# Decay exponents of a scan in four buffers of 4 positions in place of two of 8, with 256 columns of d in a tile

## The edit

A block is now 4 positions and there are four buffers of a. A tile of the exponent chain covers 4 positions, 2 batches and 256 of d, so a block has two tiles, and there are still 512 tiles of the same size. TensorE makes one with eight matmuls of 256 columns in place of four of 512. In the steady state tile q is multiplied at position 2q - 13 and exponentiated at 2q - 12, and first used at position 2q (even q) or 2q - 2 (odd q); dexp stays eight tiles ahead of VectorE, and waits as before for the tile four back. Since a tile of p_ps now holds d in another order, u and y are put in that order and back by the access patterns of their transposes and copies. The last weights go into the a buffers by quarters, as these come free.

```diff
@@ -15,9 +15,14 @@
 NV = 4
 G = 4
 GP = P // G
-BS = 8
+BS = 4
+PAIR = 2
+COLS = BATCH * BS * GP
 BLOCKS = SEQ // BS
+TILES_P = KB // PAIR * BLOCKS
 PER_CHUNK = TB // BS
+A_RING = 4
+CS = 8
 WIN = 2 * GP
 WINDOWS = SEQ // WIN
 H_RING = 6
...
@@ -30,12 +35,18 @@
 SLOTS = 2
 HB_RING = 4
 TILES_14 = 3
-TILES_IN_A = 8
-
-
-P_SLOT = {2: 1, 5: 2, 8: 3}
-EXP_SLOT = {0: 0, 3: 1, 6: 2, 9: 3}
-
+TILES_IN_A = 16
+
+
+def exp_slot(q):
+
+
+    return max(4 * q - 8 * (A_RING - 1), 2 * (q - 2))
+
+
+EXP_AT = {exp_slot(q): q for q in range(2, TILES_P)}
+P_AT = {exp_slot(q) - (2 if exp_slot(q) > 2 * (q - 2) else 0): q for q in range(2, TILES_P)}
+DEXP_AHEAD = 8
 
 EMPTIED_BY = {"ms": "root", "sel": "gate", "xp": "xpc", "dtp": "pre", "ut": "utc", "yt": "ymc", "outp": "ln1",
               "vt": "vtc", "gu": "act", "down": "dnc", "back": "ln2"}
...
@@ -195,11 +206,11 @@
         dt = [sb(f"dt{i}", [P, KB, TC]) for i in range(2)]
         BCt = [sb(f"BCt{i}", [P, 2, TC]) for i in range(2)]
 
-        dexp = sb("dexp", [P, E_RING, BATCH * BS, GP])
-        a = [sb(f"a{i}", [P, BATCH, BS, D]) for i in range(2)]
+        dexp = sb("dexp", [P, E_RING, PAIR * BATCH, BS, GP])
+        a = sb("a", [P, A_RING, BATCH, BS, D])
         u_bc = sb("u_bc", [P, U_RING, BATCH * D])
         h = sb("h", [P, H_RING, BATCH * D])
-        cz = sb("cz", [P, GP * (CZ_RING * BATCH * BS + 1)])
+        cz = sb("cz", [P, GP * (CZ_RING * BATCH * CS + 1)])
 
         U = sb("U", [P, KB, TC])
         pre = sb("pre", [P, 2, TC])
...
@@ -457,29 +468,29 @@
                                 ).then_inc(s_spread, 1)
             e.wait_ge(s_spread, 3)
 
-            def diagonals(k, blk):
-
-                q = KB * blk + k
+            def diagonals(q):
+
+                blk, half_d = q // 2, q % 2
+                c, first = blk // PER_CHUNK, BS * (blk % PER_CHUNK)
                 if blk % PER_CHUNK == 0:
-                    e.wait_ge(s_dt, 2 * (blk // PER_CHUNK) + k // 2 + 1)
+                    e.wait_ge(s_dt, 2 * c + half_d + 1)
                 if q >= E_RING:
                     e.wait_ge(s_p, q - E_RING + 1)
-                first = BS * (blk % PER_CHUNK)
-                steps = dt[blk // PER_CHUNK % 2][:, k, :].rearrange("p (b t) -> p b t", b=BATCH)[:, :, first:first + BS]
-                shape = [P, BATCH, BS, GP]
-                e.tensor_tensor(dexp[:, q % E_RING, :, :].rearrange("p (b t) j -> p b t j", b=BATCH),
+                by_step = dt[c % 2][:, PAIR * half_d:PAIR * (half_d + 1), :].rearrange("p k (b t) -> p (k b) t", b=BATCH)
+                shape = [P, PAIR * BATCH, BS, GP]
+                e.tensor_tensor(dexp[:, q % E_RING, :, :, :],
                                 spread[:, :].unsqueeze(1).unsqueeze(1).to_broadcast(shape),
-                                steps.unsqueeze(3).to_broadcast(shape), ALU.mult).then_inc(s_dexp, 1)
-
-            for blk in range(2):
-                for k in range(KB):
-                    diagonals(k, blk)
+                                by_step[:, :, first:first + BS].unsqueeze(3).to_broadcast(shape), ALU.mult
+                                ).then_inc(s_dexp, 1)
+
+            for q in range(DEXP_AHEAD):
+                diagonals(q)
             for t in range(SEQ):
-                c, blk, s = t // TB, t // BS, t % BS
-                if s % 2 == 0:
-                    if blk + 2 < BLOCKS:
+                c = t // TB
+                if t % 2 == 0:
+                    if t // 2 + DEXP_AHEAD < TILES_P:
                         e.wait_ge(s_m, BATCH * (t + 1))
-                        diagonals(s // 2, blk + 2)
+                        diagonals(t // 2 + DEXP_AHEAD)
                 else:
                     for slot in range(SLOTS * (t % TB - 1), SLOTS * (t % TB + 1)):
                         for stage, x, j in plans[c].get(slot, ()):
...
@@ -508,11 +519,11 @@
             for t in range(SEQ):
                 c, blk, s, tl = t // TB, t // BS, t % BS, t % TB
                 if s == 0:
-                    e.wait_ge(s_exp, KB * (blk + 1))
+                    e.wait_ge(s_exp, 2 * (blk + 1))
                 for b in range(BATCH):
                     if t:
                         e.wait_ge(s_h, BATCH * (t - 1) + b + 1)
-                    e.tensor_tensor(m_ps[:, b, :], a[blk % 2][:, b, s, :],
+                    e.tensor_tensor(m_ps[:, b, :], a[:, blk % A_RING, b, s, :],
                                     h[:, (t - 1) % H_RING, b * D:(b + 1) * D], ALU.mult).then_inc(s_m, 1)
                 e.wait_ge(d_u[t % U_RING], 16 * (t // U_RING + 1))
                 if t >= H_RING:
...
@@ -716,30 +725,35 @@
...
-            def exponents(blk, k, src):
-                e.wait_ge(s_p, KB * blk + k + 1)
-                if blk >= 2:
-                    e.wait_ge(s_m, BATCH * BS * (blk - 1))
-                dst = a[blk % 2][:, :, :, k * P:(k + 1) * P].rearrange("p b t (g j) -> p g (b t) j", g=G)
-                e.activation(dst, src.rearrange("p g (r j) -> p g r j", j=GP), ACT.Exp, scale=-1.0
-                             ).then_inc(s_exp, 1)
+            def exponents(q, src):
+                blk = q // 2
+                e.wait_ge(s_p, q + 1)
+                if blk >= A_RING:
+                    e.wait_ge(s_m, BATCH * BS * (blk - A_RING + 1))
+                dst = a[:, blk % A_RING, :, :, q % 2 * PAIR * P:(q % 2 + 1) * PAIR * P]
+                e.activation(dst.rearrange("p b t (x j) -> p x (b t) j", j=GP),
+                             src.rearrange("p g (i r j) -> p (g i) r j", i=PAIR, j=GP), ACT.Exp, scale=-1.0).then_inc(s_exp, 1)
 
             def window(w):
                 e.wait_ge(s_y, WIN * (w + 1))
                 if w >= 2:
                     e.wait_ge(s_ya, w - 1)
-                e.activation(y_sb[:, w % 2, :], y_ps, ACT.Copy).then_inc(s_ycp, 1)
+                for half_d in range(2):
+                    part = slice(half_d * PAIR * P, (half_d + 1) * PAIR * P)
+                    last = e.activation(y_sb[:, w % 2, part].rearrange("p (i g j) -> p g i j", i=PAIR, g=G),
+                                        y_ps[:, part].rearrange("p (g i j) -> p g i j", i=PAIR, g=G), ACT.Copy)
+                last.then_inc(s_ycp, 1)
 
             log_table()
             for slot in sorted(plans[-1]):
...
@@ -751,20 +765,22 @@
             e.wait_ge(s_zero, 1)
             columns(0)
             columns(1)
-            for k in range(KB):
-                exponents(0, k, (p_ps, banks[:, G:, :])[k % 2])
+            for q in range(2):
+                exponents(q, (p_ps, banks[:, G:, :])[q])
             for t in range(SEQ):
-                c, blk, s = t // TB, t // BS, t % BS
+                c = t // TB
                 if t >= WIN and t % WIN == 2:
                     window(t // WIN - 1)
-                if s == 5 and blk + 2 < BLOCKS:
-                    columns(blk + 2)
-                if t == SEQ - BS + 2:
-                    for j in range(TILES_IN_A):
-                        behind(LAST + 1, "tile", j)
+                if t % CS == 5 and t // CS + 2 < SEQ // CS:
+                    columns(t // CS + 2)
+                if t % BS == 1 and t > SEQ - BS * A_RING + BS:
+
+                    gone = t // BS - (BLOCKS - A_RING) - 1
+                    for j in range(TILES_IN_A // A_RING):
+                        behind(LAST + 1, "tile", gone * (TILES_IN_A // A_RING) + j)
                 for i in range(SLOTS):
-                    if SLOTS * s + i in EXP_SLOT and blk + 1 < BLOCKS:
-                        exponents(blk + 1, EXP_SLOT[SLOTS * s + i], p_ps)
+                    if SLOTS * t + i in EXP_AT:
+                        exponents(EXP_AT[SLOTS * t + i], p_ps)
                     for stage, x, j in plans[c].get(SLOTS * (t % TB) + i, ()):
                         behind(x, stage, j)
                         before(x, stage, j)
...
@@ -827,9 +843,10 @@
                     if x == 0 and j == 0:
                         e.wait_ge(s_ident, 2)
                     e.wait_ge(s_u, 2 * (x + 1))
+                    by_group = dst.rearrange("p (h g i j) -> p h i g j", h=2, g=G, i=PAIR)
                     for k in range(KB):
-                        last = e.matmul(dst[:, k * P:(k + 1) * P], U[:, k, j * TB:(j + 1) * TB], ident[:, :], start=True,
-                                        stop=True)
+                        last = e.matmul(by_group[:, k // PAIR, k % PAIR, :, :], U[:, k, j * TB:(j + 1) * TB], ident[:, :],
+                                        start=True, stop=True)
                     last.then_inc(s_ut, 1)
 
             def behind(x, stage, j):
...
@@ -899,26 +916,27 @@
                                         stop=k == KB - 1)
                     last.then_inc(s_back, 1)
 
-            def exponents(blk, k, dst):
-
-                q = KB * blk + k
+            def exponents(q, dst):
+
                 if q >= 2:
-                    e.wait_ge(s_exp, q - (1 if blk == 0 else 0))
+                    e.wait_ge(s_exp, q if q > 2 else 1)
```

(71 more changed lines are left out.)

## The computation

```python
xn = x * rsqrt(mean(x * x) + 1e-6) * norm_w
xn = xn * sigmoid((xn @ select_proj_w.T + select_proj_b) * select_gate)
delta, B, C = split(xn @ x_proj_w.T)
delta = softplus(delta @ dt_proj_w.T + dt_proj_b)
A = -exp(A_log)
for t in range(1024):                                   # h: (2, 512, 128)
    h = exp(delta[:, t, :, None] * A) * h + (delta * xn)[:, t, :, None] * B[:, t, None, :]
    y[:, t] = einsum("bdn,bn->bd", h, C[:, t])
x = layernorm(x + (y + x * D_param) @ out_proj_w.T)
out = layernorm(x + (silu(x @ w_gate.T) * (x @ w_up.T)) @ w_down.T)
```

## Baseline

| | |
|---|---|
| median of 3 runs | 2888.61 us (2886.74 to 2890.89) |
| the profiled execution, its own time | 2883.55 us |
| its span | 2881.5 us |
| VectorE busy | 2733.6 us, 95% |
| TensorE busy (matmul) | 2363.4 us, 82% |
| ScalarE busy | 1535.4 us, 53% |
| GpSimd busy | 896.0 us, 31% |
| mean granted clock of TensorE, share of full speed | 0.923 |
| first product of the scan (line 515) starts | 64.8 us |
| last pair of updates of the scan (line 525) starts | 2804.3 us |
| one product of line 515: shortest, median, longest | 679, 684, 1779 ns |
| one exponential of line 735: median | 1877 ns |

### One profiled run, no edit

The page is one execution under the profiler, slowest core; times in us unless marked ns, Lnnn a source line. Parts: engine busy times, 40 slices in busy tenths (PEclk is TensorE's granted clock), DMA queues, the critical chain, the costliest instruction groups (busy, mean ns, idle before and its releaser), DMA issues.

```text
span 2881.5 us, 38600 instructions
## 1 busy us (share of the span) xinstructions
PE 2363.4 (82%) x12928; PEld 1088.3 (38%) x12928; DVE 2733.6 (95%) x4134; ACT 1535.4 (53%) x1941; POOL 896.0 (31%) x765
## 2 busy tenths in 40 slices
PE   5776677889788987889888897888978888898887
PEld 3211123444234433344334442344423443344457
DVE  2999999999999999999999999999999999999890
ACT  5553346555556456554555546556465545644643
POOL 2232232442334323343223423244232442333220
PEclk8988999999889988899889998899978999999998
DMA  3656665777657775677756786567765777778693
GB/s 120 209 211 214 217 229 207 256 250 261 230 205 247 261 269 193 218 254 260 259 185 232 253 275 233 196 241 249 265 232 197 246 257 261 241 262 285 210 333 121
DMA packets 192432, 673.11 MB, mean 234 GB/s; under 512 B 20976, under 2 KB 26096, under 8 KB 192240
## 3 DMA queue, kind: packets, MB, share of 16 engines
q1 hardware_dynamic: 152304, 544.81, 54.5%
q10 hardware_dynamic: 39936, 125.85, 12.7%
HBM read 662.18 MB, written 8.39 MB: 233 GB/s over the span
## 4 chain that ended last, share of the span: by engine, by line
PE 41%; DVE 30%; ACT 16%; issue 13%; DMA 0%; ACTq 0%; POOL 0%; DVEq 0%; POOLq 0%
DVE h L525 18%; PE banks L780 12%; DVE banks L515 11%; PE banks L910 11%; PE banks L924 8%; ACT a L735 8%; PE banks L888 6%; ACT L535 2%; PE banks L858 1%; PE banks L854 1%; ACT v L630 1%; ACT gated L632 1%; PE banks L831 1%; ACT v L626 0%; ACT L703 0%
## 5 line engine op out<-in xcount | busy, mean ns | idle before, releaser
L735 ACT ACTIVATE a<-banks 128x2048 f32<-128x2048 f32 x512 | 960.5, 1877 | 1025.7 <-PE banks L910 967.3
L515 DVE TENSOR_TENSOR banks<-a,h 128x512 f32<-128x512 f32 x2048 | 1451.1, 749 | 36.6 <-ACT a L735 36.3
L525 DVE SCALAR_TENSOR_TENSOR h<-u_bc,BCt,banks 128x512 f32<-128x512 f32 x2048 | 1423.9, 732 | 0.0
L470 POOL TENSOR_TENSOR dexp<-spread,dt 128x512 f32<-128x512 f32 x512 | 577.5, 1128 | 1658.5 <-DVE banks L515 877.3
L910 PE MATMUL banks<-dexp,A 32*128 32x512 f32 x4096 | 641.1, 698 | 251.8 <-ACT a L735 248.6
L924 PE MATMUL banks<-h,cz 128*32 128x512 f32 x4096 | 683.6, 665 | 82.5 <-DVE h L525 57.5
L780 PE MATMUL banks<-vT,w_ring 128*128 128x256 f32 x1792 | 453.4, 400 | 60.5 <-ACT up L705 59.9
L780 PEld LDWEIGHTS banks<-vT,w_ring 128*128 128x128 f32 x1792 | 333.1, 195 | 272.8 <-ACT up L705 116.4
L910 PEld LDWEIGHTS banks<-dexp,A 32*128 32x128 f32 x4096 | 171.9, 197 | 591.9 <-ACT a L735 454.4
L924 PEld LDWEIGHTS banks<-h,cz 128*32 128x32 f32 x4096 | 103.1, 113 | 489.6 <-issue 437.1
L888 PE MATMUL banks<-gated,w_ring 128*128 128x256 f32 x896 | 219.0, 391 | 6.3 <-ACT w_dt L680 2.5
(11 more groups left out here) (134 smaller groups left out, 1161.7 us busy)
## 6 DMA issues: line engine op xcount, KB each, us to landing
u_bc<-u_scratch SPq DMA_DIRECT2D x1024, 512.0 KB, 4.6
w_ring<-in_gu_w ACTq DMA_DIRECT2D x112, 512.0 KB, 5.4
w_ring<-in_down_w ACTq DMA_DIRECT2D x56, 512.0 KB, 5.2
a<-in_gu_w ACTq DMA_DIRECT2D x16, 512.0 KB, 7.8
U<-in_xT ACTq DMA_DIRECT2D x8, 512.0 KB, 5.1
u_scratch<-t_both ACTq DMA_DIRECT2D x16, 256.0 KB, 4.7
a<-in_down_w ACTq DMA_DIRECT2D x8, 512.0 KB, 4.3
x_tok<-in_x_rows SPq DMA_DIRECT2D x15, 256.0 KB, 5.8
```

The source lines that it names most:

```text
L470: e.tensor_tensor(dexp[:, q % E_RING, :, :].rearrange("p (b t) j -> p b t j", b=BATCH), spread[:, :].unsqueeze(1).unsqueeze(1).to_broadcas ...
L515: e.tensor_tensor(m_ps[:, b, :], a[blk % 2][:, b, s, :], h[:, (t - 1) % H_RING, b * D:(b + 1) * D], ALU.mult).then_inc(s_m, 1)
L525: e.scalar_tensor_tensor(h[:, t % H_RING, part], u_bc[:, t % U_RING, part], BCt[c % 2][:, 0, b * TB + tl:b * TB + tl + 1], m_ps[:, b, :], ...
L735: e.activation(dst, src.rearrange("p g (r j) -> p g r j", j=GP), ACT.Exp, scale=-1.0).then_inc(s_exp, 1)
```

## A guess before measuring

The prediction took VectorE to bound the scan; keeping 100 of 133 us of stretched products and 30 of 36 us of waits for exponents gave 2888.6 - 130 = about 2758 us, with a range of 2708 to 2830.

## On the chip

New time over old: 0.9526, so faster.

The kernel takes 2753.23 us (median of 4 runs, 2745.6 to 2759.74) where the kernel before takes 2889.75 us: a ratio of 0.9526, 95% interval 0.9494 to 0.9557. The forecast was 2758 us, with a range of 2708 to 2830.

A forecast was written before the change was run, and what follows sets the result against it.

The forecast's parts named there:

- What bounds the kernel: VectorE's scan: nearly never idle from 64.8 us on, with 133 us of products stretched by dexps of GpSimd.
- Why that time comes back: VectorE's products: nearly every dexp should be released by VectorE and hide beside the updates; 100 of 133 us kept.
- the slack: GpSimd's dexps: the tile needed is multiplied at t - 5, where before it came half a step to two steps ahead.
- The waits for exponents: VectorE's 36.3 us of waiting: exponents ready some ten positions ahead, so most goes; 30 of the 36 kept.
- the 4 us foreseen: Start of the kernel: two exponentials needed in place of four, 2 x 1.88 = 4 us less.
- More and smaller matmuls: TensorE: 4,096 more matmuls and weight loads, 0.1 to 0.3 us more a tile, 50 to 150 us in all.
- The way to a slower kernel: TensorE: each of sixteen instructions costs as much as one of eight, 2.3 us a tile, about 2960 us; slower 0.07.
- TensorE's share of 87%: TensorE is busy 82%; a shorter scan makes that 87%, before the added matmuls and weight loads.
- Lose nothing elsewhere: Rest of the kernel: no time lost outside the products and the waits for exponents.
- the sum of 130 us: Total gain on VectorE: 100 of 133 us of products and 30 of 36 us of waits, nothing lost elsewhere.

## Afterwards

### Why the prediction was right in its number and wrong in one of its steps

The main cause of the measured gain of 136.5 us is that the new schedule spaces the tiles of exponents evenly, which the forecast did not name: that spacing alone, put into the kernel before, brought 121.5 us. So the forecast of 2758 us beside the measured 2753.2 us owes a part to luck.

**What bounds the kernel: right.** The forecast said that VectorE bounds the scan, and that 133 us of its time are products stretched by GpSimd's dexps that start at the wrong moment. The products shrank by 124.7 us, from 749 to 690 ns in the mean. One run of the new kernel that only started each dexp 0.7 us later took 2940.7 us in place of 2753.2, with the products 0.41 us longer for each of 499 dexps. A dexp that starts right behind the two products, and so with the two updates, costs nothing that can be seen: in the new kernel VectorE's products release 495 of 512, and a product takes 690 ns in the mean where the median before was 684. One that reached 0.55 us into the pair of products made it 0.41 us longer, and one that lay in it with all its 1.05 us made it 0.87 us longer (2.15 us for 1.28). Not every late dexp costs VectorE, though: in the trace of the kernel before about 120 of the 205 dexps that TensorE released overlap a stretched pair, and some 70 of the 205 are themselves slowed, to up to 2.3 us in place of 1.05. The Trainium skill, SBUF — State Buffer, section "Who interferes with whom", says that a VectorE instruction with two SBUF inputs contends with a GpSimd instruction that reads SBUF, while one with at most one SBUF input (outside the 2-port modes) does not. The traces agree: the products read a and h from SBUF and are stretched, the updates read u from SBUF and the products from PSUM and keep 735 ns in all kernels (732 to 737).

**Why that time comes back: wrong.** The forecast said that the slack is what the change moves: the tile that a dexp waits for lies five positions back in TensorE's program and no longer half a position to two, so the dexps start in time and their cost is gained. Slack does remove collisions, but that step fails on its own. Put alone into the kernel before, it took the dexps released by TensorE from 205 to 2 and the products to 706 ns, and yet brought 29 us only (2865.4 us), since VectorE's waits for exponents rose from 36 to 109 us. And the new kernel with the slack cut back to one position lost 22 us only (2775.5 us). What the runs show in its place is the even spacing. In the kernel before, the four tiles of a block were placed 1.5 positions apart with a pause behind them; the new schedule has one every 2 positions. That spacing, put into the kernel before, took 2774.2 us beside 2895.8 us: 121.5 us less, with every dexp waiting for a tile only one position back. It cut the dexps released by TensorE from 205 to 80 and the products to 696 ns, and left VectorE's waits for exponents at 40 us. The forecast saw that the tiles came late for the dexps and not why: as the waits read, tiles placed closely wait for one another, since TensorE and ScalarE take turns at each tile for over 3 us and have other work in between. TensorE's waits for ScalarE's exponentials in front of a tile were 248.6 us in the kernel before, 257.8 with the slack alone, 102.8 with even spacing, and 124.1 in the new kernel.

**The waits for exponents: right in size, small in worth.** The forecast kept 30 of 36 us. They fell by 27 us, and the start had 3.2 us of it for the 4 us foreseen (a first wait of 9.4 us for 12.6; the scan began 6.1 us sooner, but its start moves by some microseconds from run to run). The ten positions by which exponents are now ready are worth about 20 us: without them the new kernel took 2774.4 us, and VectorE waited 59.7 us.

**More and smaller matmuls: mis-sized.** The forecast put 0.1 to 0.3 us on each tile, 50 to 150 us of TensorE in all. A tile takes 1.15 us with sixteen instructions, 1.14 us with eight, and over the whole run the tiles' matmuls took 615.3 us for 641.1. The way to a slower kernel, TensorE at 2.3 us a tile, was thus off by all of its 1.14 us. TensorE's share of 87% was forecast from a shorter scan; over the whole kernel it was 86%.

**"Lose nothing elsewhere": nearly.** VectorE's updates wait 15.2 us for TensorE's rows of y, for which they never waited before, and the part behind the scan took 5.0 us more, of which 4.8 us are one wait for ScalarE's copy of y (6.12 us for 1.34). In the sum of 130 us two errors met: 124.7 us of stretched products came back where the forecast kept 100, and these 20 us were lost where it had nothing.

**Left open.** TensorE's granted clock (the mean over its levels of 1.2 and 2.4 GHz) was 0.92 of full speed in a stretch of the kernel before and 0.97 in the same stretch with even spacing, the engine being busy 342 and 363 of 400 us. A slower clock makes tiles later: at the lower level the matmuls of one take 2.09 us. How much of the 121.5 us goes through the clock was not separated; but the collisions are there at the higher clock too, with a product at 0.78 us in a stretch of the kernel before and at 0.65 us in one of the evenly spaced kernel, both granted 0.97. The edit to even spacing also puts a tile's matmuls a whole position ahead of its exponential, in place of half a position, and that was not tried by itself; nor was the new kernel with its tiles placed closely again. That the tiles are late because the two engines take turns is read from TensorE's waits and was not tested apart from the spacing.

### What to carry to other kernels

Before buying buffers or lead for a producer chain, look at how its steps are spaced: here a chain that two in-order engines serve by turns gained from getting its turns evenly over the period, and a change of three lines gave nine tenths of the gain of a rewrite. When GpSimd runs beside a VectorE that is always busy, try to let VectorE's own semaphore start it, right as VectorE turns to instructions whose second input is in PSUM: 0.7 us later it cost 187 us here. And when one cost is taken off a bound engine, ask what its next supplier can deliver: removing the collisions alone turned 94 us of them into 73 us of waiting.

### What the runs showed of the hardware that was not expected

The matmuls of a tile (32 rows, four row groups) took the same time in halves: sixteen of 256 columns 1.15 us, eight of 512 columns 1.14 us at the full clock, and both 2.09 us at half of it, weight loads included (those of the sixteen are hidden: 0.74 us for 0.31 us, at the full clock). At half of it, in the kernel before and in the new one:

```profile
503.94 2.09 PE L910 MATMUL banks<-dexp,A 32*128 32x512 f32 x8 [2.00 <-ACT a L735]
```

```profile
2355.05 2.09 PE L928 MATMUL banks<-dexp,A 32*128 32x256 f32 x16 [2.56 <-ACT a L745]
```

And GpSimd sometimes is the one who waits: a dexp that started 0.02 us before a pair of products took 2.20 us in place of 1.05, and the pair stayed at 1.29 us. So which of the two pays is not fixed by the overlap. The timeline of the kernel before (start us, us, what, [idle before]):

```profile
1514.15 2.20 POOL L470 TENSOR_TENSOR dexp<-spread,dt 128x512 f32<-128x512 f32 x1 [4.29 <-PE banks L910]
1514.17 1.29 DVE L515 TENSOR_TENSOR banks<-a,h 128x512 f32<-128x512 f32 x2
```
